# A two-layer gated cross-attention and mixture-of-experts block: the second layer's weights, values, matching and routing placed earlier

## The chip, the cores and the metric

The kernel runs on one core of one Trainium2 chip. The metric is the device time of one execution in microseconds (us), as the median of some runs. TensorE is called PE, its weight loads PEld, VectorE DVE, ScalarE ACT, GpSimd POOL and SyncE SP, as in the profile.

## The reference

Two layers follow each other; each adds a gated cross-attention and a gated mixture of experts to `x` (2 batches x 1024 tokens x 256).

```python
x = x + tanh(g_xattn[0]) * _L0_xattn_ref(_layernorm(x), ctx, W_qkv, W_proj, b_proj)      # 16 heads of 16, 77 context rows
x = x + tanh(g_ffn[0])   * _L0_ffn_ref(_layernorm(x), gate_w, w1, b1, w2, b2)            # 8 experts, top 2, gelu, 1024 wide
x = x + tanh(g_xattn[1]) * _L1_xattn_ref(_layernorm(x), ctx, Wq, Wkv, Wc)
x = x + tanh(g_ffn[1])   * _L1_ffn_ref(_layernorm(x), gate_w, w_gate, w_up, w_down, sw_gate, sw_up, sw_down, shared_gate_w)  # top 2 of 8, 352 wide, and a shared expert

def _L1_xattn_ref(q, kv, Wq, Wkv, Wc):
    qp = q @ Wq.T
    idx = argmax(qp @ kv.T, axis=-1)               # for each token the best context row
    mem = kv[idx]                                   # 1024 rows, at most 77 different ones
    mk, mv = split(mem @ Wkv.T, 2)                  # one key and value head for all 16
    attn = softmax(heads(qp) @ mk.T / sqrt(dh))
    return merge(attn @ mv) @ Wc.T
```

The gathered rows `mem` repeat, so the kernel keeps the 77 context rows, counts how often each was chosen, multiplies the values by the counts and masks out rows that nobody chose.

## The kernel before, in words

Each engine's program is written out by hand, in the order in which it runs, with semaphores between the engines. Tokens lie in 16 tiles of 128 rows (`NT`), handled in 8 pairs (`NPAIR`) while queries are made.

A layer's attention is `act_attention`, `dve_attention` and `pe_attention`. On PE it runs `keys()`, then a loop over pairs p: `turn(p)` transposes the normalised rows (they come from DVE's `measure` and `norm`, by way of POOL's `rstd`), `values(0)` stands at p == 1, `queries(p - 1)` follows, and in the second layer `match(p - 2)` multiplies queries and context rows. `values(b)` multiplies the context, repeated once per head by ACT's `repeat_context(b)`, with the value weights into PSUM. DVE's `choose(n)` takes the arg max of two pairs' matches and adds the choices up in `SQ`; `spread(b)` copies these counts out, PE's `tally(b)` sums them over tokens, DVE's `count(b)` turns them into a mask, and `build_values(b)` writes the weighted values. There are four calls of `choose`, two for each batch b.

Then comes the loop over tiles i: PE's `scores(i)`, `turn_p` and `attend` (weights transposed and multiplied with the values), `turn_o`, `project` and `turn_row` for earlier tiles; DVE's `soften(i)` (maximum and subtraction ahead of ACT's exponential), `add_attended` and `divide`. In the second layer `scores(0)` waits for `choose(3)`, and `values(1)` and `tally(1)` stand behind `scores(0)`, `count(1)` and `build_values(1)` behind `soften(0)`.

The first layer's experts (`*_experts0`) take 39 tiles of gathered rows: an up product, ACT's gelu, a down product (`down`), DVE's `keep_y`, which adds a bias row from `B2S`, and POOL's scatter-add (`add_rows`) into `sums`. When all 39 are added, SP loads X from `sums` and queues the second layer's weights. The second layer's attention weights arrive untransposed in `rq`, `rc`, `rkv` and `rg`; PE transposes them (lines 1992 to 1995) when the last `keep_y` is done, and ACT copies them into `AW` and `gwt` (lines 884 to 891). The bias rows lie in `AW` as well, under the query weights.

The second layer's experts (`*_experts1`) first take 10 tiles of the shared expert (`EARLY`), during which routing is worked out on DVE, a step per tile: `sum_up`, `find_slots`, `one_hot_tiles`, `places`, `set_shares`, `know_experts`, `know_rows`; PE's `invert` stands at tile 8. POOL then gathers the first routed rows, which PE's `turn(10)` waits for. 39 routed tiles follow, then 6 shared ones.

Of the kernel before, what the change touches and what calls it, by code (L numbers as in the profile page):

```python
# [26 lines left out]
P = 128  # L27
NB, S, D = 2, 1024, 256
NK = 77
# [70 lines left out]
def program(nc, x, ctx, g_xattn, g_ffn, wqkv0, wproj0, bproj0, gate0, w1, b1, w2, b2,  # L100
            wq1, wkv1, wc1, gate1, wg1, wu1, wd1, swg, swu, swd, sgw, out):
    with ExitStack() as stack:
# [90 lines left out]
        q_places = [take(4 * P) for _ in range(5)]  # L193

# [28 lines left out]
        B2S = AW[:, 0, 0:2 * D].rearrange("p (u d) -> p u d", u=2)  # L223
# [35 lines left out]
        ctx_raw = take(NB * D)[0:NK].rearrange("p (b d) -> p b d", b=NB)  # L259
        Xt = X[:, :].rearrange("p (t d) -> p t d", t=NT)  # L260
        xtile = x.rearrange("b (t p) d -> p (b t) d", p=P)
# [7 lines left out]
        def reach(eng, semaphore, n):  # L269


            if n > 0:
# [8 lines left out]
                  + ("s77 s77_used counted c_ready cnt_bias" if L else "xb_added"), str(L))  # L281
             for L in range(2)]
        R = [sems("onehot totals exp_in exp_out routed places_set tiles_set "
                  "rows_known shares_set "
                  + ("" if L else "w1_rows sums_read"), str(L)) for L in range(2)]
# [361 lines left out]
        def v_banks(L, b, f):  # L647


            if L and b:  # L650
                return 7, 6
            return (2 if f else 0), 1

        def act_attention(act, L):
# [3 lines left out]
            def repeat_context(b):  # L658

                reach(act, a["v_ready"], b)  # L660
                if L == 0 and b == 0:
                    act.wait_ge(U["ctx_copied"], 1)
                for k in range(KC):
                    last = nc.scalar.activation(CR[:, k].rearrange("p (h m) -> p h m", h=HH),
# [14 lines left out]

            repeat_context(0)  # L680
            for p in range(NPAIR + 1):
# [4 lines left out]
                if p == 3:  # L686
                    repeat_context(1)
# [128 lines left out]
        def act_experts1(act, keep_turned, normalise, keep_logits_t, keep_logits, weigh, factor):  # L816
# [18 lines left out]
            for i in range(n):  # L835
# [23 lines left out]
                if i == 6:  # L859
                    factor()  # L860
# [3 lines left out]
        def _(act):  # L864
# [26 lines left out]
            nc.scalar.activation(gwt[:, :, 0:NE + 1], PS[:, 6:8, 0:NE + 1], ACT.Copy).then_inc(U["w1_copied"], 1)  # L891
# [3 lines left out]
        def dve_attention(dve, L, own, route_first=None):  # L895
# [39 lines left out]
            def build_values(b):  # L935

                dve.wait_ge(a["v_ready"], b + 1)
                for f in range(nh):
                    full, part = v_banks(L, b, f)
                    rows = ROWS[JT - 1]  # L940
                    nc.vector.tensor_tensor(V[:, b, f, 0:4, :, 0:HD],
                                            PS[:, full].rearrange("p (j h d) -> p j h d", j=4, h=HH),
# [3 lines left out]
                                            PS[0:rows, part, f * P:(f + 1) * P].rearrange("p (h d) -> p h d", h=HH),  # L946
# [3 lines left out]
            def choose(n):  # L950

                b, g = n // 2, n % 2
                sc = PS[:, 5 if g else 2, 0:4 * NK].rearrange("p (t m) -> p t m", t=4)
# [1074 lines left out]
```

## Time and profile before

| what | value |
|---|---|
| median of 3 runs (lowest to highest) | 854.57 us (854.48 to 857.22) |
| the profiled execution, its own time | 854.77 us |
| its span from first to last instruction | 852.8 us |
| PE busy | 797.1 us, 93% |
| PEld busy | 686.6 us, 81% |
| POOL busy | 394.9 us, 46% |
| DVE busy | 363.5 us, 43% |
| ACT busy | 332.4 us, 39% |
| the chain that ended last: PE, DVE, DMA | 84%, 7%, 5% |
| mean granted clock of TensorE, share of full speed | 0.972 |

An execution's time is its span and some 2 us around it. Busy shares are means over stages; what sets the time in a stage is read from its own rows.

### The profile page before, as it was taken

How to read it: one execution, taken by the hardware profiler on the slowest of the kernel's cores; microseconds unless marked ns; L12 is line 12 of the kernel's file. 1: busy time of each engine (PE TensorE's matmuls, PEld its weight loads, DVE VectorE, ACT ScalarE, POOL GpSimd, SP SyncE). 2: the span in 40 equal slices, each digit the busy share in tenths (PEclk: the TensorE clock that was granted, in tenths of full speed). 3: DMA queues.
4: the chain of work that ended last, by engine and by line, in shares of the span. 5: the costliest groups of instructions: out<-in, count | busy, mean ns of one | idle time of the engine just before them, and what ended most of it. 6: DMA issues, size and time to landing. Idle time of an engine off the chain costs nothing.

```text
span 852.8 us, 16181 instructions
## 1 busy us (share of the span) xinstructions
PE 797.1 (93%) x5509; PEld 686.6 (81%) x5510; DVE 363.5 (43%) x937; ACT 332.4 (39%) x883; POOL 394.9 (46%) x482
## 2 busy tenths in 40 slices
PE   5789998799999999999995889999998999999997
PEld 5669987599999999999984878998775777777775
DVE  4658887554111111111114578777474222222227
ACT  2346664343333333333331326666441333333331
POOL 4421113666777777777733101111104666667610
PEclk9999998799999999999996989999999999999999
DMA  7901114566777777777727900100101112122228
GB/s 229 330 2 36 35 51 152 163 150 193 213 207 208 205 205 202 200 202 198 195 51 240 328 2 13 49 22 27 44 13 27 56 63 62 62 64 68 75 79 267
DMA packets 60133, 106.35 MB, mean 125 GB/s; under 512 B 9292, under 2 KB 49823, under 8 KB 55079
## 3 DMA queue, kind: packets, MB, share of 16 engines
q0 software_dynamic: 21312, 66.55, 28.8%
q1 hardware_dynamic: 38039, 38.79, 14.0%
q8 instruction: 39, 0.64, 0.3%
q10 hardware_dynamic: 720, 0.17, 0.2%
q14 instruction: 23, 0.19, 0.1%
HBM read 86.82 MB, written 18.67 MB: 124 GB/s over the span
## 4 chain that ended last, share of the span: by engine, by line
PE 84%; DVE 7%; DMA 5%; issue 2%; ACT 1%; POOL 0%; SPq 0%; DVEq 0%; POOLq 0%; ACTq 0%
PE PS L1826 17%; PE PS L1835 16%; PE PS L1910 13%; PE PS L1929 7%; PE PS L1659 7%; PE PS L1643 4%; PE PS L1679 4%; PE PS L1567 3%; PE PS L1617 3%; PE PS L1544 2%; DMA arena<-parts 2%; PE PS L1920 2%; PE PS L1901 1%; DMA X<-in_x_dram 1%; PE PS L1815 1%
## 5 line engine op out<-in xcount | busy, mean ns | idle before, releaser
L793 ACT ACTIVATE arena<-PS,arena 128x128 f32<-128x128 f32 x312 | 89.1, 369 | 175.9 <-PE PS L1826 175.8
L1826 PEld LDWEIGHTS PS<-arena,W 128*128 128x128 f32 x1248 | 147.0, 194 | 4.2 <-ACT arena L781 2.1
L1910 PE MATMUL PS<-W 128*128 (+1 forms) x440 | 148.8, 460 | 0.9 <-ACT W L821 0.9
L1826 PE MATMUL PS<-arena,W 128*128 128x128 f32 x1248 | 147.8, 277 | 1.5 <-ACT arena L781 1.4
L1835 PE MATMUL PS<-W,arena 128*128 x624 | 141.2, 379 | 0.7 <-DVE arena L1410 0.7
L1835 PEld LDWEIGHTS PS<-W,arena 128*128 128x128 f32 x624 | 115.9, 191 | 15.2 <-issue 1.1
L430 POOL TENSOR_SCALAR small<-small 128x1 f32<-128x1 f32 (+1 forms) x48 | 10.6, 221 | 229.0 <-DVE small L1041 185.3
L1410 DVE TENSOR_TENSOR arena<-PS,AW 128x256 f32<-128x256 f32 x39 | 16.6, 425 | 210.0 <-PE PS L1835 198.7
L1910 PEld LDWEIGHTS PS<-W 128*128 128x128 f32 x440 | 79.0, 190 | 28.4 <-ACT W L821 1.4
L453 POOL DMA_INDIRECT share<-shares,row_of x78 | 73.9, 947 | 23.6 <-issue 23.6
L1929 PE MATMUL PS<-W 128*128 (+1 forms) x330 | 82.0, 385 | 0.7 <-ACT W L830 0.6
L1659 PEld LDWEIGHTS PS<-W,arena 128*128 128x128 f32 (+1 forms) x640 | 81.0, 195 | 1.8
L479 POOL DMA_INDIRECT sums<-arena,row_of x39 | 64.2, 1646 | 31.6 <-DVE arena L1412 26.4
L1659 PE MATMUL PS<-W,arena 128*128 128x51 f32 (+3 forms) x640 | 78.7, 272 | 0.0
L695 ACT ACTIVATE arena<-PS 128x512 f32<-128x512 f32 (+1 forms) x96 | 47.1, 525 | 63.8 <-PE PS L1643 61.2
L1442 DVE TENSOR_TENSOR W<-PS,W 128x352 f32<-128x352 f32 x55 | 28.8, 524 | 100.3 <-PE PS L1910 97.1
L839 ACT ACTIVATE W<-PS 128x352 f32<-128x352 f32 x55 | 25.5, 464 | 111.3 <-PE PS L1910 111.3
L1929 PEld LDWEIGHTS PS<-W 128*128 128x128 f32 x330 | 59.4, 193 | 7.3 <-ACT W L830 1.2
L499 POOL DMA_INDIRECT W<-rows,row_of x39 | 37.9, 972 | 51.3 <-DVE row_of L1102 39.7
L506 POOL DMA_INDIRECT parts<-W,row_of x39 | 39.0, 1001 | 39.4 <-DVE W L1460 34.7
L1020 DVE TENSOR_REDUCE small<-PS 128x8 f32<-128x616 f32 x64 | 48.0, 792 | 9.3 <-PE PS L1617 7.4
L1643 PE MATMUL PS<-ident,arena 128*128 128x128 f32 (+1 forms) x320 | 48.9, 285 | 1.7 <-ACT arena L736 0.8
(293 smaller groups left out, 1133.9 us busy)
## 6 DMA issues: line engine op xcount, KB each, us to landing
W<-in_L_ffn_w_dram SPq DMA_DIRECT2D x8, 1024.0 KB, 12.2
rows<-XN SPq DMA_DIRECT2D x32, 128.0 KB, 1.7
arena<-parts SPq DMA_DIRECT2D x16, 256.0 KB, 4.1
W<-in_L_ffn_w_gate_dram SPq DMA_DIRECT2D x8, 352.0 KB, 7.8
W<-in_L_ffn_w_up_dram SPq DMA_DIRECT2D x8, 352.0 KB, 8.1
X<-in_x_dram SPq DMA_DIRECT2D x4, 512.0 KB, 9.9
sums<-X SPq DMA_DIRECT2D x4, 512.0 KB, 3.0
X<-sums SPq DMA_DIRECT2D x4, 512.0 KB, 5.6
```

The lines of the kernel that those rows point to most:

```text
L453: pool.indirect_dma_start(share[:, i:i + 1], None, shares[1 if L else 0 if i < FIRST else 2], bass.IndirectOffsetOnAxis(ap=row_of[:, 2, i: ...
L479: pool.indirect_dma_start(sums, bass.IndirectOffsetOnAxis(ap=row_of[:, 1, i:i + 1], axis=0), FB["Y"][:, i % 2], None, compute_op=ALU.add). ...
L506: pool.indirect_dma_start(parts, bass.IndirectOffsetOnAxis(ap=row_of[:, 1, j:j + 1], axis=0), FS["Y"][:, j % 4], None).then_inc(e[f"y_stor ...
L695: nc.scalar.activation(to, PS[0:w, 4 + (3 * i + n) % 2, 0:c * P].rearrange("p (c q) -> p c q", c=c), ACT.Copy).then_inc(a["p_copied"], 1)
L793: last = nc.scalar.activation(FB["HT"][:, u, 4 * s + c], PS[:, 2 * u + s, c * P:(c + 1) * P], ACT.Gelu, bias=BC[:, u, 4 * s + c:4 * s + c ...
L1020: last = own.mark(nc.vector.tensor_reduce(MX[:, 8 * n:8 * n + 8].rearrange("p (t g) -> p t g", t=2), PS[:, 2 * n:2 * n + 2, 0:4 * NK].rear ...
L1643: last = nc.tensor.transpose(PS[0:w, 4 + (3 * i + n) % 2, c * P:(c + 1) * P], s[:, f * HK + j * P:f * HK + j * P + w], ident[:])
L1659: last = nc.tensor.matmul(PS[:, 6, (f * HH + h0) * VW:(f * HH + h1) * VW], PT[0:ROWS[j], f, j], V[0:ROWS[j], b, 0 if L else f, j, h0:h1].r ...
L1826: last = nc.tensor.matmul(PS[:, 2 * u + s, c * P:(c + 1) * P], W1S[q][:, k, (4 * s + c) * P:(4 * s + c + 1) * P], FB["XT"][:, u, k], start ...
L1835: last = nc.tensor.matmul(PS[:, 6, 0:D], FB["HT"][:, u, c], W0b[:, bass.ds(ex * W0E + c * D, D)], start=c == 0, stop=c == FC0 - 1)
L1910: last = nc.tensor.matmul(PS[:, 2 * u + s, 0:F1], FS["XT"][:, u, k], W1a[:, bass.ds(ex * WG1 + (s * KC + k) * F1, F1)], start=k == 0, stop ...
L1929: last = nc.tensor.matmul(PS[:, 6, 0:D], FS["HT"][0:w, i % 2, c], W1b[0:w, bass.ds(ex * WD1 + c * D, D)], start=c == 0, stop=c == 2)
```

## The change

It has three parts. First, the front of the second layer's attention: `values(0)` and `values(1)` both follow `keys()`, ahead of the loop over pairs. ACT repeats the second batch's context into memory of its own (`CR_late`, the place of the last hidden tile) and copies the second batch's values from PSUM to `V_full` and `V_part` (`keep_values`). `choose` is split into `find_best` (arg max) and `add_best` (counting). The first call stands a pair later, `add_best(2)` behind `build_values(0)`, and the last batch's `find_best(3)`, `add_best(3)`, `spread(1)`, `count(1)` and `build_values(1)` stand in the loop over tiles at i = 0, 1, 2, 4 and 4. `tally(0)` stands at p == 7 instead of 8, `tally(1)` ahead of the attention of tile 3. The four matches use banks 2, 5, 2, 7; `scores(0)` waits for three of them.

Second, the routing steps of the second layer's experts stand about one tile earlier, `know_rows` ahead of `set_shares`, and PE's `invert` at tile 7.

Third, the transposes of the second layer's weights stand ahead of the first layer's last `down`, with `gwt`'s part in banks 4 and 5; `B2S` has memory of its own.

```diff
-        B2S = AW[:, 0, 0:2 * D].rearrange("p (u d) -> p u d", u=2)
...
+        V_full = ctx_at
+        B2S = ctx_at.rearrange("p (u d) -> p u d", u=2)
+        CR_late = arena[:, 0:2 * HK].rearrange("p (k n) -> p k n", k=KC)
...
+        def match_bank(n):
+            return (2, 5, 2, 7)[n]
...
+                to = CR_late if L and b else CR
+                if L and b:
+                    act.wait_ge(E[0]["yt_ready"], NS)
...
+            def keep_values():
+                act.wait_ge(a["v_ready"], 2)
+                act.wait_ge(E[0]["y_read"], NS)
+                nc.scalar.activation(V_full, PS[:, 7], ACT.Copy)
+                rows = ROWS[JT - 1]
+                nc.scalar.activation(V_part[0:rows], PS[0:rows, 1, 2 * P:3 * P], ACT.Copy).then_inc(a["v_kept"], 1)
...
             repeat_context(0)
+            if L:
+                repeat_context(1)
+                keep_values()
...
-                if L and p == 4:
-                    choose(0)
+                if L and p == 5:
+                    find_best(0)
+                    add_best(0)
             if L:
-                choose(1)
+                find_best(1)
+                add_best(1)
                 spread(0)
-                choose(2)
+                find_best(2)
                 count(0)
                 build_values(0)
-                choose(3)
-                spread(1)
+                add_best(2)
...
+                if L and i == 4:
+                    dve.wait_ge(a["o_ready"], i)
+                    count(1)
                 if 1 <= i <= NT:
                     divide(i - 1)
                 if L and i == 0:
-                    count(1)
+                    find_best(3)
+                if L and i == 1:
+                    add_best(3)
+                if L and i == 2:
+                    spread(1)
+                if L and i == 4:
                     build_values(1)
...
                 if i == 3:
                     sum_up()
+                    find_slots()
                 if i == 4:
-                    find_slots()
+                    one_hot_tiles()
                 if i == 5:
-                    one_hot_tiles()
-                if i == 6:
                     places(dve, 1, 0)
                     places(dve, 1, 1)
-                if i == 7:
+                if i == 6:
                     places(dve, 1, 2)
                     places(dve, 1, 3)
+                    know_experts()
+                if i == 7:
+                    know_rows(dve, 1, own)
                     set_shares()
-                if i == 8:
-                    know_experts()
-                    know_rows(dve, 1, own)
...
+                if L and p == 1:
+                    pe.wait_ge(a["v_kept"], 1)
...
-                        pe.wait_ge(a["s77_used"], 4)
+                        pe.wait_ge(a["s77_used"], 3)
...
             keys()
+            if L:
+                values(0)
+                values(1)
...
             over_quads(pe, step_gelu)
+            pe.wait_ge(e["h_act"], 2 * n)
+            pe.wait_ge(U["w1_raw_loaded"], 80)
+            for k in range(KC):
...
+            last.then_inc(U["w1_t"], 1)
             down(n - 1, (n - 1) % 2, expert((n - 1) % 2))
...
-                if i == 8:
+                if i == 7:
                     invert(pe, 1)
```

On PE between the layers, the kernel before has the end of the last down product (L1835), the weights' transposes (L1992 to L1995), keys (L1529), two turns (L1557), values (L1544) and the first queries (L1567), in this order:

```order
L1835 MATMUL PS<-W,arena 128x256
L1992 MATMUL PS<-ident,arena 128x128
...
L1994 MATMUL PS<-ident,arena 128x32
L1995 MATMUL PS<-ident,arena 128x9
L1529 MATMUL PS<-CT,AW 128x154 x2
L1557 MATMUL PS<-ident,XN 128x128 x8
L1544 MATMUL PS<-AW,arena 128x128 x8
L1544 MATMUL PS<-AW,arena 104x128 x2
L1567 MATMUL PS<-arena,AW 128x256 x4
L1557 MATMUL PS<-ident,XN 128x128 x4
```

In the changed kernel, on the same engine and at the same place, the transposes (L1938 and L1939 are the last two) end where the last down product (L1889) begins, and its end is followed by keys (L1576), both batches' values (L1592), the turns (L1606) and the queries (L1616):

```order
L1938 MATMUL PS<-ident,arena 128x32
L1939 MATMUL PS<-ident,arena 128x9
L1889 ISA
L1889 MATMUL PS<-W,arena 128x256
...
L1576 MATMUL PS<-CT,AW 128x154 x2
L1592 MATMUL PS<-AW,arena 128x128 x8
L1592 MATMUL PS<-AW,arena 104x128 x2
L1606 MATMUL PS<-ident,XN 128x128 x8
L1616 MATMUL PS<-arena,AW 128x256 x4
L1606 MATMUL PS<-ident,XN 128x128 x4
```

The twelve transposes moved ahead of the eight matmuls of the last down product, and values moved ahead of the turns.

On DVE in the loop over pairs, before: the norm of pair 4 (L921), the first `choose` (L957 to L968), and behind it the statistics of pair 6 (L909, L912) and the norm of pair 5:

```order
L921 TENSOR_SCALAR XN<-X,small 128x256 x2
L957 MAX W<-PS 128x8 x4
L960 MAX_INDEX W<-W,PS 128x8 x4
L963 CAST W<-W 128x4
L966 TENSOR_SCALAR SQ<-iota,W 128x77
L968 SCALAR_TENSOR_TENSOR SQ<-iota,W,SQ 128x77 x3
L909 BN_STATS small<-X 128x6 x2
L912 BN_AGGR small<-small 128x2 x2
L921 TENSOR_SCALAR XN<-X,small 128x256 x2
```

Changed (the norms are L952, the statistics L940 and L943, `find_best` L992 to L998, `add_best` L1005 and L1007):

```order
L952 TENSOR_SCALAR XN<-X,small 128x256 x2
L940 BN_STATS small<-X 128x6 x2
L943 BN_AGGR small<-small 128x2 x2
L952 TENSOR_SCALAR XN<-X,small 128x256 x2
L992 MAX W<-PS 128x8 x4
L995 MAX_INDEX W<-W,PS 128x8 x4
L998 CAST W<-W 128x4
L1005 TENSOR_SCALAR SQ<-iota,W 128x77
L1007 SCALAR_TENSOR_TENSOR SQ<-iota,W,SQ 128x77 x3
```

The norm of pair 5 moved ahead of the first arg max.

On DVE in the second layer's experts, before, from the second half of `places` (L1075): `set_shares` (L1194 to L1199), the next tile's product (L1442) and keep (L1455), `know_experts` (L1174 to L1178) and the first row of `know_rows` (L1089):

```order
L1075 TENSOR_TENSOR arena<-XN,arena 128x1024 x2
L1194 TENSOR_SCALAR arena<-wgt 128x16
...
L1199 MEMSET small 128x1
L1442 TENSOR_TENSOR W<-PS,W 128x352
L1455 SCALAR_TENSOR_TENSOR X<-PS,wgt,X 128x256
L1174 TENSOR_TENSOR arena<-XN,arena 128x273
L1177 TENSOR_REDUCE arena<-arena 128x39
L1178 CAST texp<-arena 128x39
L1089 COPY arena<-PS 128x78
```

Changed (`places` is L1123, `know_experts` L1222 to L1226, the tile's product and keep L1490 and L1503, `know_rows` from L1137):

```order
L1123 TENSOR_TENSOR arena<-XN,arena 128x1024 x2
L1222 TENSOR_TENSOR arena<-XN,arena 128x273
L1225 TENSOR_REDUCE arena<-arena 128x39
L1226 CAST texp<-arena 128x39
L1490 TENSOR_TENSOR W<-PS,W 128x352
L1503 SCALAR_TENSOR_TENSOR X<-PS,wgt,X 128x256
L1137 COPY arena<-PS 128x78
```

`know_experts` moved ahead of the tile's product, and `set_shares` behind `know_rows`.

## Rows read from the trace of the kernel before

**Rows 1.** The longest of PE's waits, 440 to 660 us: total us, times, longest
```profile
PE PS L1557 <- DVE XN L921: 9.2, 3, 6.2
```

**Rows 2.** Timeline between the layers: start, length, engine, line, operation, [idle before, releaser]
```profile
445.91 3.72 PE L1835 MATMUL PS<-W,arena 128*128 x16 [0.72 <-DVE arena L1410]
...
458.55 0.75 DVE L909 BATCH_NORM_STATS2 small<-X 128x6 f32<-128x256 f32 x2 [8.07 <-DMA X<-sums]
```

**Rows 3.** Stretches: from:to, length, each engine's busy us (instructions), granted clock, DMA
```profile
450.50:454.20 3.70, 1.65 (x12) 1.23 (x12) 0.00 (x0) 1.89 (x8) 1.58 (x1) 0.97 0.30 35
465.00:468.00 3.00, 3.00 (x17) 3.00 (x17) 2.71 (x12) 0.20 (x1) 1.14 (x3) 0.56 1.07 397
```

**Rows 4.** Timeline of PE in the second attention's loop over pairs
```profile
464.36 3.96 PE L1544 MATMUL PS<-AW,arena 128*128 128x128 f32 x20
468.16 1.89 PE L1567 MATMUL PS<-arena,AW 128*128 128x256 f32 x8
...
481.52 1.12 PE L1557 MATMUL PS<-ident,XN 128*128 128x128 f32 x4 [2.42 <-DVE XN L921]
482.43 3.03 PE L1567 MATMUL PS<-arena,AW 128*128 128x256 f32 x8
```

**Rows 5.** Timeline of PE and DVE around the second layer's first score tiles
```profile
498.57 0.67 DVE L957 MAX8 W<-PS 128x8 f32<-128x77 f32 x4
500.57 1.30 DVE L968 SCALAR_TENSOR_TENSOR SQ<-iota,W,SQ 128x77 f32<-128x77 f32 x4
500.58 0.89 PE L1617 MATMUL PS<-W 32*128 32x154 f32 x8 [3.40 <-DVE W L960]
...
505.98 1.17 PE L1593 MATMUL PS<-onec,arena 128*128 128x1 f32 x10
507.47 0.16 DVE L983 COPY small<-PS 128x5 f32<-128x5 f32 x1 [2.07 <-PE PS L1595]
508.74 0.69 DVE L941 TENSOR_TENSOR W<-PS,maskc 128x512 f32<-128x512 f32 x1
509.64 1.49 DVE L1020 TENSOR_REDUCE small<-PS 128x8 f32<-128x616 f32 x2
512.82 0.54 PE L1617 MATMUL PS<-W 32*128 32x154 f32 x8 [0.53 <-DVE arena L1025]
```

**Rows 6.** Timeline of PE: scores of tiles 0 and 2 in the first layer
```profile
47.06 0.81 PE L1617 MATMUL PS<-W 32*128 32x154 f32 x16 [0.88 <-ACT W L677]
...
56.92 0.81 PE L1617 MATMUL PS<-W 32*128 32x154 f32 x16
```

**Rows 7.** The loop over tiles, timeline, and DVE's waits for the projection, 440 to 660 us
```profile
DVE X L1036 <- PE PS L1679: 15.6, 16, 3.5
...
526.10 0.38 PE L1672 MATMUL PS<-ident,arena 128*128 128x128 f32 x2
...
530.70 0.42 DVE L1050 TENSOR_TENSOR arena<-PS,small 128x256 f32<-128x256 f32 x1
...
531.92 0.38 PE L1672 MATMUL PS<-ident,arena 128*128 128x128 f32 x2
```

**Rows 8.** Timeline around the first routed rows of the second layer's experts
```profile
643.65 1.46 PE L1929 MATMUL PS<-W 128*128 128x256 f32 x6
645.55 0.43 DVE L1174 TENSOR_TENSOR arena<-XN,arena 128x273 f32<-128x273 f32 x1
646.71 0.24 DVE L1089 COPY arena<-PS 128x78 f32<-128x78 f32 x1
648.56 0.18 DVE L1102 TENSOR_SCALAR row_of<-arena 128x39 uint32<-128x39 f32 x1
...
651.87 0.64 PE L1901 MATMUL PS<-ident,W 128*128 128x128 f32 x2 [4.06 <-DMA W<-rows,row_of]
...
658.05 1.46 PE L1929 MATMUL PS<-W 128*128 128x256 f32 x6
662.26 1.46 PE L1929 MATMUL PS<-W 128*128 x6
```

More of the change, by code:

```diff
@@ L193, in program @@
         q_places = [take(4 * P) for _ in range(5)]
+        V_part = take(P)
         take = cutter(arena)
@@ L280, in program @@
                   "o_ready o_done o_t y_ready x_added ln2_done row_t turned_copied "
-                  + ("s77 s77_used counted c_ready cnt_bias" if L else "xb_added"), str(L))
+                  + ("v_kept s77 s77_used counted c_ready cnt_bias" if L else "xb_added"), str(L))
              for L in range(2)]
-        R = [sems("onehot totals exp_in exp_out routed places_set tiles_set "
+        R = [sems("onehot totals exp_in exp_out places_set "
                   "rows_known shares_set "
-                  + ("" if L else "w1_rows sums_read"), str(L)) for L in range(2)]
+                  + ("routed tiles_set" if L else "w1_rows sums_read"), str(L)) for L in range(2)]
         E = [sems("gathered_0 gathered_1 xs_t xt_copied h_ready h_act yt_ready "
@@ L650, in v_banks, with part_col, count_place @@
             if L and b:
-                return 7, 6
+                return 7, 1
             return (2 if f else 0), 1
+        def part_col(L, b, f):
+            return 2 * P if L and b else f * P
+        def count_place(b):
+            return (6, 304) if b else (1, P)
+        def match_bank(n):
+            return (2, 5, 2, 7)[n]
         def act_attention(act, L):
@@ L935, in build_values @@
             def build_values(b):
-                dve.wait_ge(a["v_ready"], b + 1)
+                if L and b:
+                    dve.wait_ge(a["v_kept"], 1)
+                else:
+                    dve.wait_ge(a["v_ready"], b + 1)
                 for f in range(nh):
@@ L940, in build_values @@
                     rows = ROWS[JT - 1]
+                    whole = V_full if L and b else PS[:, full]
+                    rest = V_part[0:rows] if L and b else PS[0:rows, part, f * P:(f + 1) * P]
                     nc.vector.tensor_tensor(V[:, b, f, 0:4, :, 0:HD],
-                                            PS[:, full].rearrange("p (j h d) -> p j h d", j=4, h=HH),
+                                            whole.rearrange("p (j h d) -> p j h d", j=4, h=HH),
                                             mask[:, 0:4, :, None].to_broadcast([P, 4, HH, HD]), ALU.mult)
@@ L945, in build_values, with find_best @@
                     nc.vector.tensor_tensor(V[0:rows, b, f, 4, :, 0:HD],
-                                            PS[0:rows, part, f * P:(f + 1) * P].rearrange("p (h d) -> p h d", h=HH),
+                                            rest.rearrange("p (h d) -> p h d", h=HH),
                                             mask[0:rows, 4, :, None].to_broadcast([rows, HH, HD]),
                                             ALU.mult).then_inc(a["v_built"], 1)
-            def choose(n):
-                b, g = n // 2, n % 2
-                sc = PS[:, 5 if g else 2, 0:4 * NK].rearrange("p (t m) -> p t m", t=4)
+            def find_best(n):
+                sc = PS[:, match_bank(n), 0:4 * NK].rearrange("p (t m) -> p t m", t=4)
                 dve.wait_ge(a["s77"], 2 * n + 2)
@@ L1651, in attend @@
                     reach(pe, a["o_done"], i)
-                    pe.wait_ge(a["v_built"], 2 if L else (b + 1) * nh)
+                    pe.wait_ge(a["v_built"], (b + 1) * nh)
+                    if L and i == 3:
+                        tally(1)
                 for j in range(JT):
@@ L1748, in pe_attention @@
                     scores(i)
-                if L and i == 0:
-                    values(1)
-                    tally(1)
                 if 1 <= i <= NT:
```

61 lines of the change are left out of this document (32 added, 29 removed).

## The prediction

> **What bounds it.** I read the table of engines first: PE is busy 93% of the span and the chain that ended last is 84% PE. So a change can gain only where PE waits or runs at a low clock, and DVE, ACT and POOL matter only as releasers of PE. The list of PE's waits from 440 to 660 us has its longest entry at the turns: three waits for normalised rows, 9.2 us, the longest 6.2 [rows 1]; behind it stand one of 4.06 us for the first routed rows [rows 8] and one of 3.40 ahead of the first scores [rows 5]. The timelines show them from close by. Between the layers the second layer's statistics wait 8.07 us for X to come back from `sums`, until 458.55 [rows 2]; only the scatter-add of the last tile and the load behind it end later than everything else there. In the loop over pairs PE stands still 2.42 us for a norm that is queued on DVE behind the first arg max [rows 4]. Ahead of the first scores it waits for the last arg max. The granted clock after a pause is the other half of the cost: 0.56 of full speed over 465 to 468 us, mostly the 1.2 GHz level [rows 3].
>
> The sum is made against the profiled execution's own 854.77 us (span 852.8), which is 0.2 above the median of 854.57.
>
> **The weights ahead of the last down product.** In the kernel before the twelve transposes take 1.65 us of PE and the eight copies 1.89 of ACT [rows 3], beside the wait for X, so they cost nothing where they stand. Ahead of the last down product they do cost: that product, the keep, POOL's last scatter-add and SP's load of X all stand behind them. PE has a pause of 0.72 us there, in which it waits for the keep before [rows 2], and the transposes fill it: 1.65 - 0.72 = **+0.9**. No queue of POOL or SP is passed; both start what they started, 0.9 later. ACT's copies lie under the down product (3.72 us [rows 2]). Keys and both values then run while X is on its way: the down product's end moves from 449.6 to 450.5, the first turn, which follows the statistics of 458.55, is 0.9 later too. Two values take 7.9 us at the low clock [rows 4], so even then they and the four matmuls of the keys end near 460, ahead of that turn, which cannot come before the statistics (459.5) and the norm behind them; if this cover were gone, each would cost up to 3.96. ACT's second context copy and `keep_values` are needed only by the second turn. The bias rows' own memory leaves the number of their transfers as it was: 0.
>
> **Values out of the loop over pairs.** Behind the second turn PE runs `values(0)` for 3.96 us, and the first queries after it take 1.89 [rows 4]. Taken out, these rows alone would give -3.96. But the granted clock there is 0.56 and rises at the end of values [rows 3], and the fifth queries, which start after a pause, take 3.03 [rows 4]. The first queries now come in the place of values and pay 3.03 - 1.89 = 1.14, and the turn behind them, 1.12 at the low clock, about 0.5: -3.96 + 1.14 + 0.5 = **-2.3**. The Trainium skill ("TensorE: Matmul & The Clock Gate", Part 1) has a rule against the simple subtraction: half clock is the resting state, and activity, not a given instruction, releases it, so whatever runs first after an idle stretch pays. By it the term would be some -2.3, by values' own row -3.96; the row of the fifth queries agrees with it. Bounds: -3.96 with the clock up at once, -0.7 if the second queries and turn run low too.
>
> **The norm no longer behind the arg max.** DVE now does the norm of pair 5 first, so PE's wait of 2.42 goes, and with it the low turn (half of 1.12) and the low queries (1.14): **-4.1**. What is late next? The norm of pair 6 stands behind `find_best(0)` and `add_best(0)`, some 2.0 and 1.3 us by later calls of the same steps [rows 5]. The matches it needs stand on PE two pairs ahead of that turn, with 1.89 us of queries alone in each pair, beside turns and matches, so I expect no wait.
>
> **The first scores.** They now wait for three arg maxes; `find_best(3)` stands behind the first `soften`. The wait of 3.40 goes: **-3.4**. Late next is PE itself: `tally(0)` has moved ahead of the last queries, so `count(0)` and `build_values(0)` (507.47 to 509.64 for the other batch, 2.2 us [rows 5]) run beside the last queries and matches.
>
> **From the first scores to the third.** Before, 500.58 to 512.82 = 12.24 us [rows 5], with `values(1)` and `tally(1)` between on PE and `count(1)` and `build_values(1)` on DVE. All four leave. The nearest row is the first layer, which has none of them: 47.06 to 56.92 = 9.86 [rows 6], after a like pause. The second layer adds eight small matmuls to each score tile; I take 10.2, so **-2.0**. DVE's path is shorter: 0.9 to the first maximum, two times 3 for `soften`, 2.0 for `find_best(3)`, 9 in all. Bounds: 0 and, by DVE's path, -3.2.
>
> **What comes back in the loop over tiles.** `tally(1)` stands on PE ahead of the attention of tile 3: from 505.98 to DVE's read at 507.47 [rows 5], 1.5 with the hop between the engines, so **+1.4**. DVE waits about 1 us a tile for the projection (15.6 us in 16 waits) and its `divide`, done at 531.12, is 0.8 ahead of the transpose that needs it [rows 7]. `add_best(3)` (1.30) and `spread(1)` (about 0.5) hide in that. `count(1)` stands ahead of `divide(3)` and takes 507.47 to 508.74 = 1.27, which is 0.5 over the slack; `build_values(1)` (508.74 to 509.64, 0.9) delays the next `soften`, I add 0.2: **+0.7**. Bounds: 0, and all of these in the open, 1.3 + 0.5 + 1.27 + 0.9 = 4.0.
>
> **Routing a tile earlier.** An undisturbed expert tile takes 658.05 to 662.26 = 4.21. From the down product at 643.65 to the second one after, at 658.05, there are 14.40 [rows 8], so 14.40 - 2 x 4.21 = 5.98 are lost: 4.06 of wait for the gather, until 651.87, the rest at the low clock behind it. In the changed kernel `know_rows` starts a tile earlier and without `know_experts` ahead of it (645.55 to 646.71 [rows 8]): its end moves from 648.74 by 4.21 + 1.16 to 643.4. PE had the rows 3.1 after that end (648.74 to 651.87); 643.4 + 3.1 = 646.5 is 1.3 ahead of 651.87 - 4.06 = 647.8, when PE wants them. So the whole loss goes: **-5.9**. DVE takes two steps in one tile at the third and sixth tile; its product is then up to 1.2 late, but PE transposes it only behind the next up product, about 2 later. POOL: the second gather is queued behind `fetch_share(0)`, which waits for `set_shares` and SP's store of the shares, now behind `know_rows`; I put it at 650 to 651, a tile's step ahead of need at 652.1. Bounds: -5.98 and -1.9 (only the clock's part won).
>
> **Sum.** +0.9 - 2.3 - 4.1 - 3.4 - 2.0 + 1.4 + 0.7 - 5.9 = -14.7, so 854.77 - 14.7 = **840.0**.
>
> **Rivals.**
> DVE becomes the bound of the first tiles: what moved into the loop over tiles stands in the open. For it: DVE goes from one step to the next in these tiles without other pauses. Against: 1 us of wait a tile. 4.0 instead of 0.7: 843.3.
> The routed rows are late again, by the second gather: POOL's queue puts it behind the store of the shares. For it: `set_shares` is now the later step. Against: about 1 us in hand. If two thirds of the loss stays, 4.0: 844.0.
> The front doesn't move as written: `values(1)` needs the last hidden tile's memory and so ACT's copies after the last down product; if ACT comes late, values run after X is there and the turns stand behind them. For it: three stages follow each other on ACT. Against: 12 us of cover. Both values in the path: 840.0 + 7.9 = 847.9.
> The clock stays up behind the pauses: 840.0 - 1.6 at the first queries - 1.0 at the second scores = 837.4. Against: values' and the fifth queries' rows, both low behind a pause.
> Slower: PE stays at the low clock through the loop over tiles. The price: queries take 3.03 instead of 1.89 at it [rows 4], 1.6 times, and 16 tiles of 5.82 us (526.10 to 531.92 [rows 7]) would become 9.3, +56: 896. It decides if DVE's new steps leave PE a pause like the 2.42 [rows 4] in tile after tile; they stand in four tiles only, so one or two low tiles are the most that I see.
>
> **How the numbers follow.** Forecast 0.60, DVE in the open 0.13, late second gather 0.09, clock up 0.10, front not moved 0.05, slower 0.03. The predicted time is the forecast's 840.0. Its bounds reach 836.5 (values' 1.6, the third scores' 1.2, the loop's 0.7) and about 843; with DVE's and the gather's case and a little of the clock's on top the range is 836.5 to 845. A measurement tells about 0.3% (2.6 us) from no change; every case but the slower one gains more, so faster 0.95, with 0.02 left for several of the worst bounds together, same, and 0.03 slower.
>
> **What would show it.** Right: transposes ahead of the last down product with no pause before them; keys and both values done before the first turn; no wait of PE for a norm after the first; no pause of over 0.5 us ahead of the first scores other than that for queries; first to third scores about 10 us; one tile of the loop longer by about 2; no wait for a gather at the first routed tile. Wrong: a pause at the second or third routed tile, turns waiting for `v_kept`, a granted clock below 1 in the loop over tiles past the second tile, or loop tiles 1 to 5 each longer than 5.8 us.

## The result, and the profile after

The changed kernel has a median of 846.09 us over four runs (844.32 to 846.83); the kernel before had 854.93 beside it. The ratio is 0.9888, 95% interval 0.9865 to 0.9912. That is a gain of some 1.1%, where the prediction had 1.7% (840.0 us, range 836.5 to 845.0): the sign is right and a little over a third of the gain is missing. The profiled execution took 844.32 us with a span of 842.3, that is 10.45 less than the 854.77 of before.

From the page of the changed kernel, PE's busy time and the granted clock in 40 slices:

```profile
PE 797.1 (95%) x5509; PEld 687.5 (82%) x5510; DVE 363.0 (43%) x937; ACT 332.9 (40%) x885; POOL 394.7 (47%) x482
PEclk9999998799999999999998979999999999999998
```

PE's busy time is the 797.1 us that it was, although work that ran at the low clock before (the values, and the turn and queries behind the arg max [rows 4]) now runs at the full one. So other instructions have become longer, which a busy time doesn't tell apart from work; the mean granted clock went from 0.972 to 0.970. PE's waits, 440 to 660 us (total, times, longest):

```profile
PE PS L1606 <- DVE XN L952: 7.6, 2, 7.0
PE PS L1667 <- DVE arena L1065: 3.3, 1, 3.3
```

The wait in the loop over pairs [rows 1, 4] and the one ahead of the first scores [rows 5] are gone. The list has no entry for routed rows any more. One is new: the second scores wait 3.3 us for the first `soften`. PE's timeline:

```profile
446.04 3.72 PE L1889 MATMUL PS<-W,arena 128*128 x16
450.13 4.61 PE L1592 MATMUL PS<-AW,arena 128*128 128x128 f32 x40
461.75 1.12 PE L1606 MATMUL PS<-ident,XN 128*128 128x128 f32 x4 [7.01 <-DVE XN L952]
...
464.33 3.31 PE L1616 MATMUL PS<-arena,AW 128*128 128x256 f32 x8
...
467.91 1.89 PE L1616 MATMUL PS<-arena,AW 128*128 128x256 f32 x8
...
479.97 1.89 PE L1616 MATMUL PS<-arena,AW 128*128 128x256 f32 x8
...
490.70 0.54 PE L1667 MATMUL PS<-W 32*128 32x154 f32 x8
...
494.98 0.89 PE L1667 MATMUL PS<-W 32*128 32x154 f32 x8 [3.29 <-DVE arena L1065]
...
498.99 4.37 PE L1711 MATMUL PS<-W,arena 128*128 128x136 f32 x20
503.29 0.89 PE L1667 MATMUL PS<-W 32*128 32x154 f32 x8
...
510.99 0.54 PE L1667 MATMUL PS<-W 32*128 32x154 f32 x8
```

The last down product follows its transposes without a pause. Both values are done 7 us ahead of the first turn. The first queries take 3.31, the second 1.89. The first scores come 9.88 us earlier than before (490.70 against 500.58 [rows 5]). From there on the lead shrinks: 9.53 at the third scores, 7.54 at the fourth (510.99 against 518.53 in the trace of before). The products of the attention between them (L1711) take 4.37 us for 20. The windows tell why (from:to, length, PE busy, granted clock, DMA):

```profile
493.00:494.00 1.00, 0.00 (x0) 1.00 0.00 0
494.00:495.00 1.00, 0.02 (x3) 0.75 0.00 0
495.00:508.00 13.00, 13.00 (x92) 0.50 0.00 1
508.00:509.00 1.00, 1.00 (x11) 0.92 0.00 0
```

The clock falls at 494.5, in the pause, and PE then works 13 us without a gap at the 1.2 GHz level. Before, `values(1)` and `tally(1)` ran in that place.

The routed rows (POOL's gather L503 and share fetch L457, PE's first routed turn L1965 and the down product L1993):

```profile
637.87 1.08 POOL L503 DMA_INDIRECT W<-rows,row_of  x1 [34.30 <-DVE row_of L1150]
641.23 0.98 POOL L457 DMA_INDIRECT share<-shares,row_of  x1 [2.27 <-DMA shares<-wgt]
642.51 0.95 POOL L503 DMA_INDIRECT W<-rows,row_of  x1 [0.30 <-PE PS L1965]
646.31 1.46 PE L1993 MATMUL PS<-W 128*128 128x256 f32 x6
```

The product that stood at 658.05 [rows 8] now stands at 646.31, 11.74 earlier, without a wait. The span ends only 10.5 earlier, because of its last instructions on PE:

```profile
832.05 1.46 PE L1993 MATMUL PS<-W 128*128 128x256 f32 x6
834.59 0.55 PE L1984 MATMUL PS<-ident,W 128*128 128x128 f32 x3 [1.08 <-DVE W L1490]
835.78 2.90 PE L1993 MATMUL PS<-W 128*128 128x256 f32 x6 [0.64 <-ACT W L861]
```

The last down product takes 2.90 us (1.56 before): behind two short pauses the clock fell at 835.8, as it began.

### The profile page after: what moved, and what is told of

Same layout as the page of the kernel before. It is cut to its first block, busy times and chain, and to the rows that moved or that the text cites. A ratio compares the mean times of both kernels' runs of the same rounds, so it can differ in the third digit from the quotient of the medians.

```text
span 842.3 us, 16186 instructions
## 1 busy us (share of the span) xinstructions
PE 797.1 (95%) x5509; PEld 687.5 (82%) x5510; DVE 363.0 (43%) x937; ACT 332.9 (40%) x885; POOL 394.7 (47%) x482
## 4 chain that ended last, share of the span: by engine, by line
PE 86%; DVE 6%; DMA 4%; issue 2%; ACT 1%; POOL 0%; SPq 0%; DVEq 0%; POOLq 0%; ACTq 0%
PE PS L1880 17%; PE PS L1889 16%; PE PS L1974 14%; PE PS L1993 8%; PE PS L1711 7%; PE PS L1693 5%; PE PS L1734 4%; PE PS L1616 3%; PE PS L1667 3%; PE PS L1984 2%; DMA arena<-parts 2%; PE PS L1965 1%; PE PS L1592 1%; DMA X<-in_x_dram 1%; PE PS L1869 1%
## 5 line engine op out<-in xcount | busy, mean ns | idle before, releaser
L1889 PE MATMUL PS<-W,arena 128*128 x624 | 141.2, 379 | 0.0
L1889 PEld LDWEIGHTS PS<-W,arena 128*128 128x128 f32 x624 | 115.9, 191 | 14.1
L434 POOL TENSOR_SCALAR small<-small 128x1 f32<-128x1 f32 (+1 forms) x48 | 10.5, 219 | 222.4 <-DVE small L1081 183.2
L1458 DVE TENSOR_TENSOR arena<-PS,arena 128x256 f32<-128x256 f32 x39 | 16.6, 425 | 210.5 <-PE PS L1889 192.7
L457 POOL DMA_INDIRECT share<-shares,row_of x78 | 73.9, 947 | 25.6 <-issue 23.0
L1711 PEld LDWEIGHTS PS<-W,arena 128*128 128x128 f32 (+1 forms) x640 | 83.3, 200 | 1.7
L1993 PE MATMUL PS<-W 128*128 (+1 forms) x330 | 82.0, 385 | 0.7 <-ACT W L861 0.6
L1711 PE MATMUL PS<-W,arena 128*128 128x51 f32 (+3 forms) x640 | 81.0, 277 | 0.0
L1490 DVE TENSOR_TENSOR W<-PS,W 128x352 f32<-128x352 f32 x55 | 28.8, 524 | 101.4 <-PE PS L1974 98.1
L1993 PEld LDWEIGHTS PS<-W 128*128 128x128 f32 x330 | 59.4, 193 | 7.4 <-ACT W L861 1.2
L503 POOL DMA_INDIRECT W<-rows,row_of x39 | 37.9, 971 | 45.9 <-DVE row_of L1150 34.3
L1693 PE MATMUL PS<-ident,arena 128*128 128x128 f32 (+1 forms) x320 | 50.9, 294 | 1.2 <-ACT arena L767 0.8
```

The costliest lines, as they stand in the source:

```text
L457: pool.indirect_dma_start(share[:, i:i + 1], None, shares[1 if L else 0 if i < FIRST else 2], bass.IndirectOffsetOnAxis(ap=row_of[:, 2, i: ...
L1693: last = nc.tensor.transpose(PS[0:w, 4 + (3 * i + n) % 2, c * P:(c + 1) * P], s[:, f * HK + j * P:f * HK + j * P + w], ident[:])
L1711: last = nc.tensor.matmul(PS[:, 6, (f * HH + h0) * VW:(f * HH + h1) * VW], PT[0:ROWS[j], f, j], V[0:ROWS[j], b, 0 if L else f, j, h0:h1].r ...
L1889: last = nc.tensor.matmul(PS[:, 6, 0:D], FB["HT"][:, u, c], W0b[:, bass.ds(ex * W0E + c * D, D)], start=c == 0, stop=c == FC0 - 1)
L1993: last = nc.tensor.matmul(PS[:, 6, 0:D], FS["HT"][0:w, i % 2, c], W1b[0:w, bass.ds(ex * WD1 + c * D, D)], start=c == 0, stop=c == 2)
```

## The experiments

The theory: the missing gain is low clock behind the pause between the first and the second scores, which the change has emptied. The rival: DVE's steps that moved into the first tiles hold PE up there. Each ratio is to the kernel before on the same chip; the runs of one kernel spread by 2 to 10 us, so sizes are read from profiles where they can be.

**The changed kernel again.** No edit.

> The changed kernel itself, for a second profile of it. Its profiled execution took 844.32 us, its three others 846.04 to 846.83 at a lower mean clock. If the place at which the low clock begins and ends differs from execution to execution, this profile shows other starts or lengths of the low stretches (so far: 456 to 467.9, 494.7 to 508.1, and from 835.9 on) with the same order of work, and a median of 844 to 847. If something else makes the difference (a transfer that lands later), a wait for a DMA will be longer by some 1.9 us.

Median 844.94 (841.54 to 848.94), ratio 0.9878, 0.9845 to 0.9911. The profile again has a low stretch behind the first scores, 493.3 to 507.0, and the first to third scores again take 12.59 us (489.58 to 502.17). The last down product of the first layer begins at 444.89 instead of 446.04, with the same code ahead of it. The low stretches of the first layer differ: this profile has them at 39 to 46 and 53 to 56 us, the other at 51 to 54 and at 136 to 143 us. So where the low clock falls changes from execution to execution, and the first layer alone moves what stands behind it by a us or more.

**A fill behind the first scores.**

```diff
+            def warm(m):
+                for _ in range(m):
+                    nc.tensor.matmul(PS[:, 4, 0:D], AW[:, 0, 0:P], AW[:, 1, 0:D], start=True, stop=True)
...
                     scores(i)
+                if L and i == 0:
+                    warm(14)
```

> Adds 14 matmuls of 128x256 on PE behind the first scores, into a free bank; nothing reads them, so they only keep PE busy in the 3.3 us in which it waits for the first soften. Clock theory (the pause lets the clock fall and everything from the second scores to about 508 us runs at 1.2 GHz): granted clock 1.0 from 491 to 508, first to third scores 10 to 10.5 us instead of 12.6, the fourth scores another 2 earlier, 3 to 4.5 us less in all: 841.5 to 843. DVE rival (find_best(3) between the two softens, add_best(3) behind the second, hold PE up): the clock may be up, but the third scores come as late as now, with a wait of PE for DVE of over 1.5 us ahead of them: 845.5 to 846.5. If the fill itself runs at the low clock it ends some 3 us late: 848 to 849.

Ratio 0.9818, 0.9789 to 0.9846 (840.6 us), 4.3 less than the changed kernel beside it. The clock stays up, but the fill takes 6.31 us, from 494.31, and the second scores wait for it until 500.55. First to third scores are therefore still 12.0 us; the gain is the tile behind them, which runs at full clock (third to fourth scores 5.72 us instead of 7.70). The figure expected for that stretch was a miss. By the medians the gain is near the upper end of the expected 3 to 4.5 us, but the profile shows 2.5 of it between the first and the fourth scores, and where the rest lies is not shown.

**Half the fill.** `warm(7)` in its place.

> The fill behind the first scores cut from 14 matmuls to 7. The 14 took 6.31 us at full clock and held the second scores up by some 2.8 us (they stood at 500.55, the first soften was done at 497.5); 7 take 3.2, within the pause of 3.3 to 3.7. Clock theory: the clock stays up as with 14 and the second scores come 2.8 us earlier, first to third scores 9.3 to 9.8 us, 837.5 to 838.5 on the median scale on which the changed kernel has 844.9 and 14 matmuls 840.6. If DVE (find_best(3) between the softens) is what bounds these tiles once the clock is up: a wait of PE for DVE of 1 us or more ahead of the third scores, and 839 to 840.5. If 7 are too few to hold the clock: about 844.

Ratio 0.9781, 0.9737 to 0.9825 (837.02 us). The timeline of PE, and its window from the first to the sixth scores:

```profile
495.74 0.54 PE L1667 MATMUL PS<-W 32*128 32x154 f32 x8
...
496.65 3.29 PE L1789 MATMUL PS<-AW 128*128 128x256 f32 x14
500.01 0.54 PE L1667 MATMUL PS<-W 32*128 32x154 f32 x8
...
504.98 0.54 PE L1667 MATMUL PS<-W 32*128 32x154 f32 x8
...
510.75 0.54 PE L1667 MATMUL PS<-W 32*128 32x154 f32 x8
```

```profile
495.70:523.50 27.80, 27.06 (x286) 1.00 0.03 11
```

First to third scores 9.24 us, third to fourth 5.77, no wait for DVE of the kind that the rival needs. From the first to the fourth scores that is 15.01 us instead of 20.29. These products do nothing but keep PE busy, and DVE's steps stand where they stood, so this decides for the clock and against DVE. What the fill is worth is the 5.3 us of that stretch. The medians' ratios (0.9878 to 0.9781) say some 8, but by their intervals it may be anything from 4 to 13 us, and the profiled run itself took 842.53, as the first layer's last down product stood at 451.06 in it.

**Routing undone.** The steps of DVE, ACT and PE where they stood before:

```diff
...
+                if i == 7:
                     places(dve, 1, 2)
                     places(dve, 1, 3)
+                    set_shares()
+                if i == 8:
                     know_experts()
-                if i == 7:
                     know_rows(dve, 1, own)
-                    set_shares()
...
-                if i == 7:
+                if i == 8:
                     invert(pe, 1)
```

> The changed kernel with its routing part undone (DVE's steps, PE's invert and ACT's factor where they stood before). If routing gained what the trace says (the ninth down product 5.97 us earlier than what the attention had gained): the wait of about 4 us for the first routed rows is back and the time is 5.4 to 6.5 us more, 851.5 to 852.6. If the attention's gain would have been eaten by that wait anyway or part of the routing gain came from elsewhere: 2 to 4 us more.

Ratio 0.996, 0.9937 to 0.9982 (852.08 us), 7.1 more than the changed kernel by medians. By profiles it is 849.40 against 842.02; 1.48 of that already stands ahead of the first layer's last down product (446.37 against 444.89), which leaves 5.90. The wait is back, with a down product at the low clock behind it:

```profile
646.51 0.69 PE L1966 MATMUL PS<-ident,W 128*128 128x128 f32 x2 [4.11 <-DMA W<-rows,row_of]
647.00 2.77 PE L1994 MATMUL PS<-W 128*128 128x256 f32 x6
```

**Weights behind the last down product.** Unlike in the kernel before, they do not wait for the last keep there.

```diff
             over_quads(pe, step_gelu)
-            pe.wait_ge(e["h_act"], 2 * n)
+            down(n - 1, (n - 1) % 2, expert((n - 1) % 2))
             pe.wait_ge(U["w1_raw_loaded"], 80)
...
             last.then_inc(U["w1_t"], 1)
-            down(n - 1, (n - 1) % 2, expert((n - 1) % 2))
```

> The changed kernel with the transposes of the second layer's weights behind the last down product again, with no wait for the last keep (their banks are free). If the price of +0.9 that the prediction put on the place ahead of the product is real: the last down product starts 0.7 to 0.9 us earlier, so do the scatter-add, the load of X and the first turn; keys and both values still end before it; 0.7 to 0.9 us less, 845.2 to 845.4. If X comes when it did anyway (the statistics stand at 458.52 in the changed kernel, 458.55 before): within 0.3 us, 845.8 to 846.4. If values end behind the turn: 1 to 3 us more.

Ratio 0.9799, 0.9771 to 0.9827 (838.39 us): 6.5 us less, which none of the three answers had. The timeline of PE, and its windows around the second scores:

```profile
443.99 3.72 PE L1889 MATMUL PS<-W,arena 128*128 x16 [0.72 <-DVE arena L1458]
...
488.66 0.54 PE L1667 MATMUL PS<-W 32*128 32x154 f32 x8
...
492.93 0.75 PE L1667 MATMUL PS<-W 32*128 32x154 f32 x8 [3.29 <-DVE arena L1065]
...
498.95 0.54 PE L1667 MATMUL PS<-W 32*128 32x154 f32 x8
...
504.67 0.54 PE L1667 MATMUL PS<-W 32*128 32x154 f32 x8
```

```profile
493.00:494.00 1.00, 1.00 (x20) 0.57 0.00 0
494.00:496.00 2.00, 2.00 (x19) 0.50 0.00 0
496.00:497.00 1.00, 1.00 (x9) 0.72 0.00 0
```

The last down product stands 4.34 us behind the one before it, as in the kernel before, against 5.01 in the changed kernel (441.03 to 446.04): 0.67 us is what the place ahead of it costs. The rest is the clock: the same pause of 3.29 us is there, but the low stretch behind it ends at 496.6, 3.4 us long instead of 13.6, and the fourth scores come 16.01 us behind the first instead of 20.26 in the changed kernel's second profile.

**Both.** Weights behind, and `warm(7)` behind the first scores.

> Weights behind the last down product and the fill of 7 behind the first scores. The first alone gave 6.5 us, of which its profile shows 0.9 at the first turn and the rest as a low stretch behind the first scores of 3.4 us instead of 13.6. If that low stretch is what both edits act on, the two don't add up: the second scores and those behind them lose nothing, so 1 to 1.5 us less than with the weights alone, 836.9 to 837.6. If the weights' place gains by something else (6 us) and the fill by the clock (7 us with the shorter fill), they add up: 831 to 833.

Ratio 0.9776, 0.9733 to 0.9819 (836.58 us). Fill and place don't add up (that would have been 831 to 833), so it is one low stretch on which both act; in the profile no low stretch is left from 462.3 us to the end of PE's work.

**More fills.** As before, with `warm(2)` behind values and behind the first turn, and in the last tile two products ahead of the transposes and one ahead of the down product.

> The one before, with fills of two matmuls each behind values and behind the first turn (pauses of 1.28 and 1.02 us), two ahead of the last tile's transposes and one ahead of its down product. Clock theory: granted clock 1.0 from 452 to the end, the first queries 1.89 instead of 3.2 us, the last down product 1.56 instead of 2.9: 1.5 to 3 us less than without these, 834 to 836. If pauses of about 1 us don't set the clock (it fell at 462.4 for some other reason) or the fills run at the low clock and overrun: the same within 0.7 or more.

Ratio 0.9797, 0.9752 to 0.9842 (836.98 us): no gain that can be told, so the expected 1.5 to 3 us are not there. In the profile the first queries take 1.89 us and the last down product 1.57, but in the profile without these fills they take 1.89 and 1.56 as well, and from the last first-layer down product to the sixth scores there are 71.64 us against 71.74. The profile with them still has a low stretch at 454.2 to 457.6, ahead of the first turn.

**A fill in the wait for X.** The changed kernel with `warm(7)` behind the first scores and `warm(14)` behind values.

> The changed kernel (weights ahead of the last down product) with the fill of 7 behind the first scores and one of 14 between values and the first turn, in which PE waits 7 us for X: 6.3 us at full clock. Clock theory: no low stretch from 450 to 510, turns 0.6 and first queries 1.9 us: 2 to 2.5 us less than with the fill behind the scores alone, 835.3 to 836.3, and with it the prediction's term for values reaches the -3.96 of values' own row instead of -2.3. If the load of X shares something with PE's work, X comes later and the gain is less than 1.

Ratio 0.9827, 0.9783 to 0.9871 (840.71 us; its profiled run 833.88). By the median it missed the expected 835.3 to 836.3. The profiled run is fast for the most part by what lies ahead of this place: the first layer's last down product stands at 442.97 us, against 451.06 in the profile of the fill behind the scores alone. The other five runs, 837.57 to 842.71, had a mean granted clock of 0.978 to 0.984 instead of 0.988. The profile shows what the clock is worth there:

```profile
452.80 4.91 PE L1789 MATMUL PS<-AW 128*128 128x256 f32 x22
...
461.03 1.89 PE L1616 MATMUL PS<-arena,AW 128*128 128x256 f32 x8
463.63 0.66 PE L1606 MATMUL PS<-ident,XN 128*128 128x128 f32 x4 [0.71 <-DVE XN L952]
464.13 1.89 PE L1616 MATMUL PS<-arena,AW 128*128 128x256 f32 x8
```

The first queries take 1.89 instead of 3.31, but the third turn then waits 0.71 for its norm, so the first turn to the second queries takes 5.27 us (from 458.86) against 6.16 in the changed kernel: 0.9, not 2. The same 5.27 stands in the profile of the kernel with both edits, which has no fill there and whose low stretch ended ahead of the first turn; so it is what the clock is worth there, and not shown to be this fill's doing.

**The first arg max early again.** On the kernel with both edits:

```diff
-                if L and p == 5:
+                if L and p == 4:
                     find_best(0)
                     add_best(0)
```

> Weights behind the last down product and the fill of 7 behind the second layer's first scores, but the first arg max and its counting a pair earlier on DVE again, ahead of the norm of pair 5, as in the kernel before. If the norm's place is what removed PE's wait of 2.42 us in the loop over pairs: that wait is back, by 2 to 2.5 us, with a low stretch behind it of 3.4 us or more, and the first scores come 2.4 to 4.5 us later after the first turn than the 28.05 of the same kernel without this edit; 839 to 841. If moving values out of the loop has made room for it: no wait of over 0.5 us, and 836 to 837.5.

Ratio 0.9839, 0.9806 to 0.9872 (842.77 us; by the ratio to the 854.16 us that the kernel before took beside the kernel with both edits, 840.4, within the expected 839 to 841). The wait is back to the hundredth:

```profile
479.13 0.66 PE L1606 MATMUL PS<-ident,XN 128*128 128x128 f32 x4 [2.42 <-DVE XN L952]
```

The first scores come 31.45 us behind the first turn instead of 28.05. No low stretch follows this time (the turn takes 0.66, the queries 1.89), which the expectation had wrong; 0.75 of the 3.4 us lies ahead of the second queries (6.02 against 5.27 us behind the first turn), where the clock is low in this profile and not in the other.

**The first layer too.** The kernel with both edits, and `warm(7)` behind the first scores in both layers.

> Weights behind the last down product and the fill of 7 behind the first scores, in both layers. In the first layer, which this change doesn't touch, PE waits 3.2 us for the first soften too, and the low stretch behind it was 3.4 us long in some profiles and 13.7 in others; the last down product of the first layer stood between 443 and 451 us with it. If that is the spread between executions of one kernel: the first layer's low stretch behind the scores is gone in the profile, the last down product stands at 443 us or earlier, and the runs lie within 4 us of each other, at a median of 831 to 834 on the scale on which the fill in the second layer alone has 836.6. If the spread comes from transfers of weights: the median within 1 us of that and the spread 6 us as now.

Ratio 0.9755, 0.9722 to 0.9788 (835.66 us, 832.9 to 837.72). The stretch is gone in the first layer, as its window shows, and the last down product stands at 441.43. By the median it isn't told apart from the kernel without it, and the spread went from 6.1 to 4.8 us. Which of the two expected cases this is stays open: 835.66 lies within 1 us of the other kernel's 836.58, but the ratio puts it 1.8 us lower, and the spread lies between the 4 and the 6 us.

```profile
45.00:130.00 85.00, 83.16 (x814) 1.00 0.11 34
```

**Still more fills.** `warm(5)` ahead of the first layer's last turn, and the last tile's fills.

> The one before, with a fill of 5 ahead of the first layer's last turn (PE waits 3.0 us there for a norm) and the fills in the last tile. Clock theory: the low stretch at 39 to 46 us goes, the last queries take 3.8 instead of 4.8 us and the last down product 1.56: 1 to 2.5 us less than the one before, 829.5 to 832. If what follows those pauses waits for other engines anyway: the same within 0.7.

Ratio 0.9743, 0.971 to 0.9777 (834.97 us, 831.45 to 837.5). The profile has no low stretch at 39 to 46 us, but neither has that of the run before, so nothing is shown for these fills; by the time it is the same as the one before. Its median is the lowest here and it beats both kernels, but its interval overlaps those of the other three versions with both edits and no late norm (0.9755, 0.9776 and 0.9797).

## Why the prediction was wrong

Term by term, from the two profiled executions (PE's starts). Rows of before that the table uses and that are not shown so far:

```profile
486.58 1.89 PE L1567 MATMUL PS<-arena,AW 128*128 128x256 f32 x8
...
518.53 0.54 PE L1617 MATMUL PS<-W 32*128 32x154 f32 x8
...
535.90 0.54 PE L1617 MATMUL PS<-W 32*128 32x154 f32 x8
```

And of the changed kernel, the seventh scores:

```profile
530.12 0.54 PE L1667 MATMUL PS<-W 32*128 32x154 f32 x8
```

| step | said | measured |
|---|---|---|
| weights ahead of the last down product | +0.9 | +0.67 (5.01 against 4.34 behind the product before) |
| values out of the loop over pairs | -2.3 | -2.4 (second queries 467.91 against 470.32, first turn alike) |
| norm no longer behind the arg max | -4.1 | -4.2 (second to sixth queries 12.06 against 16.26) |
| the first scores | -3.4 | -3.3 (from the sixth queries 10.73 against 14.00) |
| first to third scores | -2.0 | +0.35 (12.59 against 12.24) |
| third to fourth scores | 0 | +2.0 (7.70 against 5.71) |
| tally and DVE's steps in the loop, to the seventh scores | +2.1 | +1.8 (19.13 against 17.37) |
| routing | -5.9 | -6.0 (11.74 at the product of 646.31, 5.78 at the seventh scores) |
| last down product | 0 | +1.3 (2.90 against 1.56) |

The failed step is "From the first scores to the third". It took the first layer's 9.86 us [rows 6] as the price, "after a like pause". The pause is alike, but the row was one draw of two. In that profile the low stretch of the first layer lasted 3.4 us; behind the same pause it lasted 13.7 in others. The changed kernel got the long one in both of its profiles. Where it was 3.4 us long in the second layer too, in the run with the weights behind, the first to the third scores took 10.29 us and the third to the fourth 5.72: the 10.2 and the 0 of the prediction. With the clock up the stretch takes 9.24, near the bound that DVE's path gave. So the row was read rightly, and what was mis-sized is how long the clock stays low: with -2.0 and 0 said, +0.35 and +2.0 were measured, 4.35 us together, about what the profiled execution's 844.32 lies above 840.0; the smaller misses cancel: the last product's +1.3 against the first turn, which stands where it stood and not 0.9 later, as the products ahead were 0.54 us earlier in this execution (441.03 against 441.57). Against the kernel before the emptied place is worth 3.0 us with the clock up (9.24 against 12.24), part of it clock too, as PE ran at the low level there until 505.2 before; the long stretch takes that back and 2.0 more from the fourth scores. The bounds, 0 and -3.2, did not contain a loss, and nothing in the sum held the tile behind.

The second miss is small: nothing in the sum had the last product, where the clock fell or not from profile to profile (2.90, 1.56 or 1.57 in every other profile).

The values term was weighed against the Trainium skill ("TensorE: Matmul & The Clock Gate", Part 1): the resting state is half clock, and whatever runs first after an idle stretch pays. The trace agrees: -2.4 by the second queries, not -3.96, and in runs whose clock was up from the first turn to the second queries, 0.9 more. That the sum fits is in part luck: values freed 3.80 and not 3.96 (464.36 to 468.16 [rows 4]), the first queries paid 1.42 instead of 1.14 (3.31 against 1.89), and the turn behind them, for which 0.5 was added, took 0.60 at full clock. The place behind the first scores was charged at the low clock as well, by the first layer's row, and the rival with the clock up puts 1.0 on it; the charge was for a stretch of 3.4 us, and one of 13.7 came.

Of the rivals, "DVE becomes the bound" and "late second gather" didn't come: the second gather is issued at 642.51 and the wait stays away. "The front doesn't move" didn't either. "The clock stays up" is about what the fills made of it. "Slower" was written as a low clock in tile after tile, with "one or two low tiles are the most that I see". Between one and two came, from the second scores until 508.2, not from DVE's new steps but from the pause that was left without work. Of the signs of being wrong that the prediction named, this is the one that showed: a granted clock below 1 past the second tile.

## What to carry to other kernels

Before work is moved away from a place, look at what stands ahead of it: if a pause is there, the work may have been its cover, and what takes its place is priced at the low clock, for as long as rows of other executions have shown it to last, not at one lucky row. Where no useful work fits into such a pause, a few products that nobody reads, sized to end before the wait does, took 5.3 us out of one stretch here, of some 845. A busy time that stays although work has left the low clock says that other instructions have become longer: look at the clock by stretch.

## What the runs showed of the hardware

The length of a low stretch behind one and the same pause has two values here. In the first layer, the windows of two profiles: the kernel before, where the second scores begin at 51.09, and the kernel with both edits, where they begin at 53.19.

```profile
51.00:52.00 1.00, 0.92 (x16) 0.61 0.00 0
52.00:54.00 2.00, 2.00 (x16) 0.50 0.00 0
54.00:55.00 1.00, 1.00 (x8) 0.68 0.00 0
```

```profile
52.00:53.00 1.00, 0.00 (x0) 0.82 0.00 0
53.00:66.00 13.00, 12.81 (x79) 0.50 0.01 1
66.00:67.00 1.00, 1.00 (x8) 0.85 0.00 0
```

In the first the clock falls at 51.2, 0.1 us after the second scores began, and is back at 54.6; in the second it falls at 52.6, 0.6 ahead of them, and is back at 66.3, although PE is busy 12.81 of 13 us. Over all profiles with this pause unfilled, in either layer, a fall 0.5 to 0.7 us ahead of the second scores came with 13.6 or 13.7 us (six times), one from 0.3 ahead of them to 0.9 behind with 3.4 (nine times). Why PE's work does not bring the clock back for so long was not tried, nor why moving the weights put the second layer's fall on the short side. One profile shows that it did; four of that kernel's five runs had a mean granted clock of 0.980 to 0.982, as the profiled one, and one had 0.974. The Trainium skill (same page and part) says that one kernel differs from run to run in how many products run at the low clock; the trace agrees, with 3.4 against 13.7 us, and the first layer's last down product began anywhere from 442.97 to 451.06 us without a fill in that layer.
